# A recommendation tower on one core: where in TensorE's order the second layer of a unit stands

## The chip, the cores and the metric

The kernel runs on one core of a Trainium2 chip. The time is device microseconds of one execution, 362.02 us as the median of three runs of the kernel before (361.9 to 362.1).

## The reference, cut to what matters

Each of 2048 samples has a dense vector and 26 indices into tables of 128-wide rows. The 27 vectors of a sample are multiplied with each other, the 351 products of pairs are put beside the dense vector, and three layers follow, all in float32.

```python
e = stack([tbl_f[ids[:, f]] for f in range(26)], axis=1)        # 2048 x 26 x 128
T = concatenate([r_dense[:, None, :], e], axis=1)               # 2048 x 27 x 128
Z = einsum('bnd,bmd->bnm', T, T)
h = concatenate([Z[:, iu0, iu1], r_dense], axis=1)              # pairs n < m: 2048 x 479
h = maximum(h @ W_top1 + b_top1, 0)                             # 479 -> 512
h = maximum(h @ W_top2 + b_top2, 0)                             # 512 -> 256
y = h @ W_top3                                                  # 256 -> 1
```

## The kernel before

The 2048 samples are cut into 16 tiles of 128, and two tiles (l = 0 and 1) make a unit u of 256 samples: eight units, 0 to 7, and END is 7. Every engine has its own list of work, written out by hand for each unit; semaphores tie the lists together, and each engine takes its list strictly in order.

The vectors of a tile come in two ways. For 16 of the tables GpSimd (POOL) gathers rows by index with one indirect DMA per table and tile (L425), in five rounds; TensorE transposes each round into a PSUM bank (`turn(u, l, r)`, L773) and ScalarE copies it into T (`turn_out`, L625). For the ten small tables the row is found by a product: VectorE compares the unit's indices with 0 to 7 (`compare(u, at)`, L474), which gives one-hot matrices, and TensorE multiplies the table, kept as a high and a low part, with them (`look(u, g)`, L763). The ten tables go in six groups, four of two and then two of one; ScalarE copies a group into T (`look_out`, L617 for two tables, L613 for one). The one-hot matrix has two buffers. Turns and lookups share four PSUM banks.

When T of a tile is whole, TensorE multiplies it with itself in four blocks (`products(u, l, b)`, L790), which alternate between two banks; VectorE copies each block out (`gram_out`, L497) and so frees its bank. Products of tile l = 0 wait until ScalarE has copied out the last turn of the tile and the last lookup of the unit, `look(u, 5)`. SP then stores the products of the unit to DRAM and loads the pairs back in the layout that the first layer wants (`shuffle`). One cycle later TensorE does `layer1` of that unit (16 matmuls, L810), ScalarE the ReLU (`h1_out`, L640), TensorE `layer2` (16 matmuls, L820, into `mlp_ps[:, 0]`) and VectorE the bias, the ReLU and the third layer in one function (`y_out`, L507 and L511).

One cycle of TensorE's loop, for 1 < u < END, is in order: turn(u,1,0); layer2(u-2); products(u,0) in four blocks; turn(u,1,1); look(u+1,0); look(u+1,1); turn(u,1,2); look(u+1,2); layer1(u-1) in three pieces with turn(u,1,3) and turn(u,1,4) between them; products(u,1); turn(u+1,0,0); turn(u+1,0,1); look(u+1,3); turn(u+1,0,2); turn(u+1,0,3); look(u+1,4); turn(u+1,0,4); look(u+1,5). In units 0 and 1 there is no layer2, in unit 0 no layer1 either. Unit 7 has no lookups of a next unit, and its own two layers follow at the end, tile by tile.

VectorE's list in the same cycle: gram_out(u,0); compare(u+1,2) to compare(u+1,5); y_out(u-2); compare(u+1,6) and (u+1,7); dense_out(u,1), the copy of the dense vector; gram_out(u,1); compare(u+1,8) and (u+1,9); compare(u+2,0); dense_out(u+1,0); compare(u+2,1). A compare waits until the lookup two places earlier has been multiplied. `layer2(u)` waits for the ReLUs of layer1(u), and layer1(u+1) for y_out(u), whose bank it writes.

Of the kernel before, what the change touches and what calls it, by code (L numbers as in the profile page):

```python
# [63 lines left out]
def dlrm_tower(nc, r_dense, ids, tables, W1, b1, W2, b2, W3, out):  # L64
# [8 lines left out]
    END = UNITS - 1  # L73
# [31 lines left out]
    with ExitStack() as ctx:  # L105
# [104 lines left out]
        def looks(u):  # L210
            return LOOKS if u else LOOKS_FIRST
# [8 lines left out]
        def split_count(k):  # L220

            return looked.index(k) + 1
# [211 lines left out]
        def _(dve):  # L434
# [13 lines left out]
            def rest(k):  # L448

                i = split_count(k) - 1  # L450
                dve.wait_ge(top_ready, i + 1)
                if k in WHOLE:
                    dve.wait_ge(hi_ready, i + 1)

                for c in range(0, CH, 2):
                    minus = nc.vector.tensor_tensor(tab_lo[:VP, k, c:c + 2], raw[k][:VP, c:c + 2],  # L456
                                                    top[2 if k in WHOLE else i % 2][:VP, c:c + 2], ALU.subtract)
                minus.then_inc(lo_ready, 1)
# [5 lines left out]
            def compare(u, at):  # L464

                k = (looked if u else looked_first)[at]
                if u == 0:
                    dve.wait_ge(ids_relative, k // 2 * 2 + 2)
                else:
                    dve.wait_ge(ids_relative, K * (u + 1))  # L470
                if K * u + at >= 2:
                    dve.wait_ge(hot_looked, K * u + at - 1)
                for c in range(CH):
                    eq = nc.vector.tensor_scalar(hot[:VP, at % 2, c], ids_near[:VP, u % 2, k], float(c), None,  # L474
                                                 ALU.is_equal)
                eq.then_inc(hot_ready, 1)
# [13 lines left out]
            def gram_out(u, l):  # L490
                if u == 0 and l == 0:
                    dve.wait_ge(hi_ready, len(in_turn))
                if u > 0 and l == 0:
                    dve.wait_ge(dots_stored, STORED * u)
                for b, (first, end) in enumerate(pieces(u, l)):
                    dve.wait_ge(gram_done, BLOCKS * (2 * u + l) + b + 1)
                    nc.vector.tensor_copy(gram[:, :, :, l * NI + first:l * NI + end],  # L497
                                          gram_ps[:, b % 2, 0:2 * (end - first) * NV]
                                          .rearrange("p (i s n) -> p s n i", s=2, n=NV)).then_inc(gram_free, 1)

            def y_out(u):

                if u == 0:
                    dve.wait_ge(weights_landed, WEIGHTS)
                dve.wait_ge(l2_done, u + 1)
                sums = mlp_ps[:, 0]
                nc.vector.tensor_tensor(sums, sums, bias2[:].rearrange("p (l f) -> p l f", l=1).to_broadcast([P, 2, F2]),  # L507
                                        ALU.add).then_inc(biased, 1)
                dve.wait_ge(biased, u + 1)
                for l in range(2):  # L510
                    nc.vector.scalar_tensor_tensor(sums[:, l], sums[:, l], 0.0, w3[:], ALU.max, ALU.mult,  # L511
                                                   accum_out=y[:, 2 * u + l:2 * u + l + 1]).then_inc(y_ready, 1)
# [36 lines left out]
            for u in range(END):  # L549
                gram_out(u, 0)  # L550
                for at in range(2, 6):
                    compare(u + 1, at)
                if u > 1:
                    y_out(u - 2)
                if u == 0:
                    dense_out(u, 1)
                    lead(WHOLE[0])
                    compare(u + 1, 6)
                    rest(WHOLE[0])
                else:  # L560
                    compare(u + 1, 6)
                    compare(u + 1, 7)
                    dense_out(u, 1)
                gram_out(u, 1)
                if u == 0:
                    lead(WHOLE[1])
                    compare(u + 1, 7)
                    rest(WHOLE[1])
                compare(u + 1, 8)
                if u == 0:  # L570
                    lead(WHOLE[2])
                compare(u + 1, 9)
                if u == 0:
                    rest(WHOLE[2])
                if u + 2 < UNITS:
                    compare(u + 2, 0)
                dense_out(u + 1, 0)
                if u + 2 < UNITS:
                    compare(u + 2, 1)
            gram_out(END, 0)  # L580
            y_out(END - 2)
            dense_out(END, 1)
            gram_out(END, 1)
            y_out(END - 1)
# [153 lines left out]
        def _(pe):  # L738
# [6 lines left out]
            def look(u, g):  # L745
                bank = take_bank(("look", u, g))
                for k in looks(u)[g]:
                    at, slot = sorted(looks(u)[g]).index(k), (look_count(u, k) - 1) % 2
                    dst = look_ps[:, bank, at * Q:(at + 1) * Q]
                    pe.wait_ge(hot_ready, look_count(u, k))  # L750
                    if u == 0 and k in WHOLE:
                        pe.wait_ge(raw_landed[k], 32)
                        for c in range(CH):
                            mm = pe.matmul(dst, raw[k][:VP, c], hot[:VP, slot, c].bitcast(F32),  # L754
                                           start=(c == 0), stop=(c == CH - 1))
                        mm.then_inc(hot_looked, 1)
                        continue
                    if u <= 1:
                        pe.wait_ge(hi_ready, split_count(k))
                        pe.wait_ge(lo_ready, split_count(k))  # L760
                    for c in range(CH):
                        for half, w in enumerate((tab_hi, tab_lo)):
                            mm = pe.matmul(dst, w[:VP, k, c], hot[:VP, slot, c],  # L763
                                           start=(c == 0 and half == 0), stop=(c == CH - 1 and half == 1))
                    mm.then_inc(hot_looked, 1)

            def turn(u, l, r):
                if r == dense_round:
                    pe.wait_ge(dense_landed[l], 16 * (u + 1))
                pe.wait_ge(rows_landed[l][r], 16 * (len(rounds[r]) - (r == dense_round)) * (u + 1))  # L770
                bank = take_bank(("turn", u, l, r))
                for i, n in enumerate(rounds[r]):
                    mm = pe.transpose(look_ps[:, bank, i * P:(i + 1) * P], rows[:, l, place[n], :], ident[:])  # L773
                mm.then_inc(turned, 1)
# [40 lines left out]
            def layer2(u):  # L815

                pe.wait_ge(h1_ready, F1C * (u + 1))
                for l in range(2):
                    for c in range(F1C):
                        mm = pe.matmul(mlp_ps[:, 0, l], h1[:, c, l * P:(l + 1) * P], w2[:, c],  # L820
                                       start=(c == 0), stop=(c == F1C - 1))
                mm.then_inc(l2_done, 1)
# [67 lines left out]
            pe.wait_ge(ids_t_ready, UNITS)  # L890
            for u in range(END):
                turn(u, 1, 0)
                if u > 1:
                    layer2(u - 2)
                for b in range(BLOCKS):
                    products(u, 0, b)
                turn(u, 1, 1)
                look(u + 1, 0)
                if u > 0:
                    look(u + 1, 1)  # L900
                    turn(u, 1, 2)
                    look(u + 1, 2)
                    layer1(u - 1, 0, 8)
                    turn(u, 1, 3)
                    layer1(u - 1, 8, 12)
                    turn(u, 1, 4)
                    layer1(u - 1, 12, 16)
                else:
                    turn(u, 1, 2)
                    look(u + 1, 1)  # L910
                    turn(u, 1, 3)
                    turn(u, 1, 4)
                    look(u + 1, 2)
                for b in range(BLOCKS):
                    products(u, 1, b)
                turn(u + 1, 0, 0)
                turn(u + 1, 0, 1)
                look(u + 1, 3)
                turn(u + 1, 0, 2)
                turn(u + 1, 0, 3)  # L920
                look(u + 1, 4)
                turn(u + 1, 0, 4)
                look(u + 1, 5)
            turn(END, 1, 0)
            layer2(END - 2)
            for b in range(BLOCKS):
                products(END, 0, b)
            turn(END, 1, 1)
# [41 lines left out]
```

## Time and profile before

| | |
|---|---|
| median of three runs | 362.02 us |
| the profiled run | 363.14 us |
| its span, first to last instruction | 361.3 us |
| mean granted TensorE clock | 0.995 of full speed |
| TensorE matmuls (PE) busy | 341.2 us, 94% |
| weight loads (PEld) busy | 318.8 us, 88% |
| GpSimd (POOL) busy | 255.4 us, 71% |
| VectorE (DVE) busy | 224.6 us, 62% |
| ScalarE (ACT) busy | 173.0 us, 48% |
| share of the chain that ended last | PE 83%, DVE 10%, ACT 3%, issue 2%, DMA 1% |

The profile is of one execution. A row of a timeline gives the start in us from the span's start, the length in us, the engine, the line of the kernel, the operation, what it writes and reads, how many instructions were merged (x), and in brackets the idle time of that engine just before and what ended it. Matmuls are pipelined and their ends are modelled, so the distance from start to start is a better measure of TensorE than the sum of lengths. In the chain of waits a row has only start, length and what was on the chain.

### The profile page before, as it was taken

The numbers are of one execution on the slowest core, as the hardware profiler recorded it, in microseconds if no ns is written. First come the engines' busy times: TensorE is split into PE (matmuls) and PEld (weight loads), VectorE is DVE, ScalarE is ACT, GpSimd is POOL, SyncE is SP. The second block draws the span as 40 slices with busy tenths as digits, with TensorE's granted clock in tenths as the row PEclk, the third lists the DMA queues.
The fourth block names the chain that finished last, engine by engine and source line by source line (L and its number), as shares of the span: only waits on it lengthen the run. The fifth ranks groups of instructions, "written<-read, shape, count | busy, mean of one in ns | idle before, by whom it ended". The sixth has DMA issues, their size and how long they took to land.

```text
span 361.3 us, 9930 instructions
## 1 busy us (share of the span) xinstructions
PE 341.2 (94%) x4044; PEld 318.8 (88%) x4044; DVE 224.6 (62%) x815; ACT 173.0 (48%) x220; POOL 255.4 (71%) x263
## 2 busy tenths in 40 slices
PE   3998699779999999999999999999999999999997
PEld 1897699669989999999989999999989999898896
DVE  3989968796836568384946568374945569344131
ACT  4267736552357424861357424861347523562511
POOL 6777777777777777777777777777777777777000
PEclk9999999899999999999999999999999999999999
DMA  7998242354624621255224621255124521253330
GB/s 205 248 247 224 57 136 61 79 132 120 193 60 116 168 76 51 61 144 164 53 58 113 185 64 53 61 134 176 52 59 103 136 54 52 61 135 94 76 45 19
DMA packets 45878, 39.07 MB, mean 108 GB/s; under 512 B 32930, under 2 KB 39113, under 8 KB 45834
## 3 DMA queue, kind: packets, MB, share of 16 engines
q1 hardware_dynamic: 36014, 21.40, 22.6%
q0 software_dynamic: 8192, 16.79, 18.5%
q8 instruction: 32, 0.52, 0.6%
q10 hardware_dynamic: 1628, 0.25, 0.5%
q14 instruction: 12, 0.10, 0.1%
HBM read 32.40 MB, written 6.02 MB: 106 GB/s over the span
## 4 chain that ended last, share of the span: by engine, by line
PE 83%; DVE 10%; ACT 3%; issue 2%; DMA 1%; SPq 0%; DVEq 0%; ACTq 0%
PE look_ps L763 34%; PE gram_ps L790 15%; PE mlp_ps L810 13%; PE look_ps L773 7%; DVE hot L474 7%; PE mlp_ps L820 7%; PE look_ps L754 3%; DVE tab_lo L456 1%; ACT T L625 1%; PE look_ps L831 1%; PE look_ps L853 1%; DMA ids_all<-in_ids_dram 1%; ACT T L617 1%; ACT T L613 1%; DVE gram L445 1%
## 5 line engine op out<-in xcount | busy, mean ns | idle before, releaser
L425 POOL DMA_INDIRECT rows<-in_tbl_dram,ids_all x240 | 237.3, 989 | 73.1 <-issue 72.2
L474 DVE TENSOR_SCALAR hot<-ids_near 125x256 fp32r<-125x256 f16 x640 | 148.6, 304 | 42.0 <-PE look_ps L763 32.4
L763 PE MATMUL look_ps<-hot,tab_hi 125*128 125x256 f32 x616 | 154.0, 290 | 8.4 <-DVE hot L474 4.9
L763 PE MATMUL look_ps<-hot,tab_lo 125*128 125x256 f32 x616 | 149.7, 283 | 0.0
L763 PEld LDWEIGHTS look_ps<-hot,tab_hi 125*128 125x128 f32 x616 | 117.6, 191 | 11.6 <-issue 4.4
L763 PEld LDWEIGHTS look_ps<-hot,tab_lo 125*128 125x128 f32 x616 | 117.9, 191 | 0.1
L625 ACT COPY T<-look_ps 128x384 f32<-128x384 f32 (+1 forms) x80 | 84.0, 1097 | 56.5 <-PE look_ps L773 56.5
L617 ACT COPY T<-look_ps 128x512 f32<-128x512 f32 x32 | 38.6, 1207 | 79.6 <-PE look_ps L763 79.6
L497 DVE COPY gram<-gram_ps 128x486 f32<-128x486 f32 (+1 forms) x64 | 38.7, 608 | 40.5 <-PE gram_ps L790 40.1
L790 PEld LDWEIGHTS gram_ps<-T 128*54 128x54 f32 x2048 | 55.1, 132 | 8.4 <-issue 4.0
L790 PE MATMUL gram_ps<-T 128*54 128x54 f32 x2048 | 57.5, 217 | 3.1 <-DVE gram L497 2.0
L810 PE MATMUL mlp_ps<-pairs,w 117*128 117x256 f32 x168 | 41.0, 379 | 0.0
L773 PE MATMUL look_ps<-ident,rows 128*128 128x128 f32 x272 | 41.0, 276 | 0.0
L773 PEld LDWEIGHTS look_ps<-ident,rows 128*128 128x128 f32 x272 | 31.3, 141 | 2.5
L810 PEld LDWEIGHTS mlp_ps<-pairs,w 117*128 117x128 f32 x168 | 30.1, 190 | 3.3
L487 DVE COPY dense<-T 128x128 f32<-128x128 f32 x16 | 4.7, 294 | 36.7 <-ACT T L625 36.7
L640 ACT ACTIVATE h<-mlp_ps,bias 128x128 f32<-128x128 f32 x56 | 16.2, 379 | 20.9 <-PE mlp_ps L810 20.9
L820 PE MATMUL mlp_ps<-w,h 128*128 128x256 f32 x112 | 25.4, 380 | 0.0
L820 PEld LDWEIGHTS mlp_ps<-w,h 128*128 128x128 f32 x112 | 20.7, 190 | 2.6
L425 POOL DMA_INDIRECT rows<-in_tbl_dram,ids_first x16 | 17.3, 1084 | 5.8 <-issue 4.6
L602 ACT ACTIVATE ids_near<-ids_near,minus_row 125x2560 f16<-125x2560 f16 x7 | 17.1, 2439 | 0.0
L810 PE MATMUL mlp_ps<-dense,w 128*128 128x256 f32 x56 | 16.7, 379 | 0.0
(74 smaller groups left out, 139.9 us busy)
## 6 DMA issues: line engine op xcount, KB each, us to landing
dots<-gram SPq DMA_DIRECT2D x28, 182.2 KB
ids_near<-ids_rows SPq DMA_DIRECT2D x7, 640.0 KB
rows<-in_tbl_dram,ids_all POOLq DMA_INDIRECT x240
T<-in_tbl_dram SPq DMA_DIRECT2D x5, 448.0 KB
pairs<-dots SPq DMA_DIRECT2D x14, 117.0 KB
rows<-in_r_dense_dram SPq DMA_DIRECT2D x16, 64.0 KB
gram<-in_tbl_dram SPq DMA_DIRECT2D x2, 448.0 KB
pairs<-dots SPq DMA_DIRECT2D x7, 104.0 KB
```

The source lines that it names most:

```text
L425: pool.indirect_dma_start(rows[:, t % 2, place[n], :], None, tables[n - 1], bass.IndirectOffsetOnAxis(ap=index[:, n - 1:n].bitcast(U32), a ...
L474: eq = nc.vector.tensor_scalar(hot[:VP, at % 2, c], ids_near[:VP, u % 2, k], float(c), None, ALU.is_equal)
L497: nc.vector.tensor_copy(gram[:, :, :, l * NI + first:l * NI + end], gram_ps[:, b % 2, 0:2 * (end - first) * NV] .rearrange("p (i s n) -> p ...
L602: nc.scalar.activation(ids_near[:VP, u % 2], ids_near[:VP, u % 2], ACT.Identity, bias=minus_row[:VP]).then_inc(ids_relative, K)
L617: nc.scalar.copy(T_unit(u)[:, :, :, n0:n1 + 1:n1 - n0].rearrange("p l q n -> p n l q"), src.rearrange("p (n l q) -> p n l q", n=2, l=2)).t ...
L625: nc.scalar.copy(T_tile(u, l)[:, :, n:n + cnt].rearrange("p q n -> p n q"), look_ps[:, bank_of(("turn", u, l, r)), 0:cnt * P].rearrange("p ...
L640: relu = nc.scalar.activation(by_sample[:, g], by_pair[:, g], ACT.Relu, bias=bias1[:, f:f + 1])
L763: mm = pe.matmul(dst, w[:VP, k, c], hot[:VP, slot, c], start=(c == 0 and half == 0), stop=(c == CH - 1 and half == 1))
L773: mm = pe.transpose(look_ps[:, bank, i * P:(i + 1) * P], rows[:, l, place[n], :], ident[:])
L790: mm = pe.matmul(gram_ps[64 * g:64 * g + 2 * NV, b % 2, at:at + 2 * NV], src[:, g, i], src[:, g, i], start=True, stop=True)
L810: mm = pe.matmul(mlp_ps[:, f * 2 // F1C, f % 2], w1[:kk, c, f * P:(f + 1) * P], rhs, start=(c == 0), stop=(c == PC))
L820: mm = pe.matmul(mlp_ps[:, 0, l], h1[:, c, l * P:(l + 1) * P], w2[:, c], start=(c == 0), stop=(c == F1C - 1))
```

## The change

layer2 of a unit moves forward by half a cycle. Instead of layer2(u-2) behind turn(u,1,0), in front of products(u,0), TensorE does layer2(u-1) in the second half of the cycle, between look(u+1,3) and turn(u+1,0,2), for u from 1 to 6. VectorE's y_out moves with it: from between compare(u+1,5) and compare(u+1,6) to between compare(u+1,9) and compare(u+2,0). layer2(6) and the two layers of unit 7 stay at the end; layer2(5) leaves the end part for the loop. layer1 stays where it was, and no instruction is added or taken out.

```diff
@@ VectorE, for u in range(END) @@
                 for at in range(2, 6):
                     compare(u + 1, at)
-                if u > 1:
-                    y_out(u - 2)
                 if u == 0:
                     dense_out(u, 1)
@@
                 compare(u + 1, 9)
                 if u == 0:
                     rest(WHOLE[2])
+                else:
+                    y_out(u - 1)
                 if u + 2 < UNITS:
                     compare(u + 2, 0)
                 dense_out(u + 1, 0)
                 if u + 2 < UNITS:
                     compare(u + 2, 1)
             gram_out(END, 0)
-            y_out(END - 2)
             dense_out(END, 1)
@@ TensorE, for u in range(END) @@
                 turn(u, 1, 0)
-                if u > 1:
-                    layer2(u - 2)
                 for b in range(BLOCKS):
                     products(u, 0, b)
@@
                 look(u + 1, 3)
+                if u > 0:
+                    layer2(u - 1)
                 turn(u + 1, 0, 2)
                 turn(u + 1, 0, 3)
                 look(u + 1, 4)
                 turn(u + 1, 0, 4)
                 look(u + 1, 5)
             turn(END, 1, 0)
-            layer2(END - 2)
             for b in range(BLOCKS):
                 products(END, 0, b)
```

## Rows read from the trace of the kernel before

**Rows 1.** The page: busy us by engine, and one costliest group (busy, mean ns).

```profile
PE 341.2 (94%) x4044; PEld 318.8 (88%) x4044; DVE 224.6 (62%) x815; ACT 173.0 (48%) x220; POOL 255.4 (71%) x263
...
L763 PE MATMUL look_ps<-hot,tab_lo 125*128 125x256 f32 x616 | 149.7, 283 | 0.0
```

**Rows 2.** The chain of waits (start, length, what), unit 4 and its second half.

```profile
202.17 3.46 PE mlp_ps L820 x16
...
234.00 3.83 PE look_ps L763 x32
237.84 0.77 PE look_ps L773 x7
238.60 1.92 PE look_ps L763 x16
```

**Rows 3.** Busy time by stretch: window, length, PE, PEld, DVE, ACT, POOL, granted clock, DMA.

```profile
160.00:201.60 41.60, 41.34 (x507) 39.13 (x506) 26.15 (x99) 20.52 (x26) 31.85 (x33) 1.00 0.38 98
```

**Rows 4.** Timeline, unit 4, from turn(4,1,0) to turn(4,1,1), with its layer2.

```profile
201.68 0.49 PE L773 MATMUL look_ps<-ident,rows 128*128 128x128 f32 x3
201.88 0.67 ACT L613 COPY T<-look_ps 128x256 f32<-128x256 f32 x1 [0.55 <-PE look_ps L763]
...
202.01 3.62 PE L820 MATMUL mlp_ps<-w,h 128*128 128x256 f32 x16
...
205.56 3.49 PE L790 MATMUL gram_ps<-T 128*54 128x54 f32 x128
...
208.98 0.66 PE L773 MATMUL look_ps<-ident,rows 128*128 128x128 f32 x4
```

**Rows 5.** Timeline, unit 1, the same place, which has no layer2.

```profile
81.85 0.49 PE L773 MATMUL look_ps<-ident,rows 128*128 128x128 f32 x3
...
82.05 0.67 ACT L613 COPY T<-look_ps 128x256 f32<-128x256 f32 x1 [2.54 <-PE look_ps L763]
...
82.12 1.84 DVE L474 TENSOR_SCALAR hot<-ids_near 125x256 fp32r<-125x256 f16 x8 [0.55 <-PE look_ps L763]
...
82.81 3.62 PE L790 MATMUL gram_ps<-T 128*54 128x54 f32 x128 [0.47 <-ACT T L613]
...
83.88 0.49 DVE L497 COPY gram<-gram_ps 128x324 f32<-128x324 f32 x1
...
86.36 0.66 PE L773 MATMUL look_ps<-ident,rows 128*128 128x128 f32 x4
```

**Rows 6.** Timeline, unit 6, VectorE's compare behind the last lookup.

```profile
283.85 2.05 DVE L474 TENSOR_SCALAR hot<-ids_near 125x256 fp32r<-125x256 f16 x8 [0.21 <-PE look_ps L763]
```

**Rows 7.** Timeline, unit 7, turn(7,1,0) and turn(7,1,1).

```profile
324.58 0.49 PE L773 MATMUL look_ps<-ident,rows 128*128 128x128 f32 x3
...
331.88 0.66 PE L773 MATMUL look_ps<-ident,rows 128*128 128x128 f32 x4
```

**Rows 8.** Timeline, ScalarE, the last ReLUs of layer1(3) in unit 4's cycle.

```profile
229.76 1.15 ACT L640 ACTIVATE h<-mlp_ps,bias 128x128 f32<-128x128 f32 x4 [0.81 <-PE mlp_ps L810]
```

**Rows 9.** Timeline, VectorE, y_out(5), its first and last instruction.

```profile
332.57 0.69 DVE L507 TENSOR_TENSOR mlp_ps<-mlp_ps,bias 128x512 f32<-128x512 f32 x1
...
334.03 0.14 DVE L511 DVE_READ_ACCUMULATOR mlp_ps<-mlp_ps,w 128x1 f32 x1
```

**Rows 10.** Timeline, turn(4,0,4) and the dense load on SP's queue.

```profile
199.43 0.49 PE L773 MATMUL look_ps<-ident,rows 128*128 128x128 f32 x3
...
203.82 0.36 SPq L318 DMA_DIRECT2D rows<-in_r_dense_dram  x1
```

**Rows 11.** Timeline, the last gather and the turn that reads its rows.

```profile
334.17 0.94 POOL L425 DMA_INDIRECT rows<-in_tbl_dram,ids_all  x1 [0.31 <-issue]
...
339.19 0.49 PE L773 MATMUL look_ps<-ident,rows 128*128 128x128 f32 x3
```

**Rows 12.** Busy time by stretch, two waits of the start (columns as in rows 3).

```profile
64.30:67.70 3.40, 2.93 (x64) 2.94 (x66) 1.59 (x4) 1.07 (x1) 2.66 (x3) 0.58 0.39 100
...
77.50:79.90 2.40, 0.23 (x3) 0.07 (x1) 1.95 (x8) 2.00 (x3) 1.79 (x3) 1.00 0.72 169
```

## The prediction

> **What bounds the kernel now.** I read the page's engine line first: TensorE is busy for 341.2 of 361.3 us, far ahead of every other engine [rows 1]. The chain of waits agrees: in a steady stretch it is TensorE after TensorE with no other engine between, and the second layer stands on it like everything else, 3.46 us for its 16 matmuls [rows 2]. Third, the busy time by stretch: from 160.0 to 201.6 us, about one cycle of the loop, TensorE is idle for 41.60 - 41.34 = 0.26 us [rows 3]. So the kernel is a queue of TensorE work in a hand-written order. Moving work that stays on TensorE changes the time in two ways only: by what the moved piece was covering at its old place, and by what it covers at its new one.
>
> **The old place.** Before the change layer2(u-2) stands between turn(u,1,0) and products(u,0,0). These products read all of tile (u,0), so they wait until ScalarE has copied out the last lookup, look(u,5). The reader should look at unit 4 [rows 4]. The turn starts at 201.68; the copy of that lookup (L613) runs from 201.88 for 0.67, to 202.55; TensorE is in layer2 from 202.01 and starts the products at 205.56, three microseconds after the copy was done. The next turn starts at 208.98. From turn to turn that is 208.98 - 201.68 = 7.30 us with the second layer inside.
>
> The same trace holds the place without its second layer, since layer2 runs only for u > 1. In unit 1 [rows 5] the turn starts at 81.85, the copy ends at 82.05 + 0.67 = 82.72 and the products start at 82.81, with TensorE shown idle for 0.47 ahead of them on account of that copy. The products also take longer: VectorE is in compare(2,1) from 82.12, which stands ahead of gram_out(1,0) in its queue, so the first bank is read out only from 83.88 and the third block of products waits for it. The next turn starts at 86.36, so from turn to turn it is 4.51 us. Taking layer2 out of this place therefore frees 7.30 - 4.51 = 2.79 us and not its full 3.46. Unit 1 has the same instructions in the same queues here as units 2 to 7 will have, so I take it as the price.
>
> Two corrections. The compare there takes 1.84 in unit 1 [rows 5] but 2.05 in unit 6 [rows 6], and gram_out starts behind it; of the units 2 to 6 two (5 and 6) show the longer one, so there I add 0.2. Unit 7 has no compare behind its last lookup, so its products do not stretch: in unit 4 they take 208.98 - 205.56 = 3.42 to the next turn [rows 4], in unit 1 86.36 - 82.81 = 3.55 [rows 5], which is 0.13 less. At both ends unit 7 has the shape of unit 4: 331.88 - 324.58 = 7.30 [rows 7].
>
> **The new place.** Layer2(u-1) goes between look(u+1,3) and turn(u+1,0,2). Today TensorE goes from one to the other without a break: 234.00 + 3.83 = 237.83 for the lookup, the turns at 237.84 for 0.77, the next lookup at 238.60 [rows 2]. There is nothing to cover, so the layer costs its full length, 3.46 [rows 2]. At its old place 0.09 more passes: 205.56 - 202.01 = 3.55 [rows 4]. I take 3.46, which is the chain's pitch, and keep 0.09 for the range.
>
> **The sum.** Net per unit 3.46 - 2.79 = +0.67. Six second layers move (units 0 to 5), and the places that lose their cover are in front of the products of units 2 to 7. Units 2 to 4: 3 x 0.67 = 2.01. Units 5 and 6: 2 x 0.87 = 1.74. Unit 7: 0.67 - 0.13 = 0.54. Together 4.3 us. Nothing is taken out: the same matmuls, copies and DMAs run, in another order. The bounds from the same rows are 6 x 0.54 = 3.2 us (gram_out late nowhere) and 6 x (0.87 + 0.09) = 5.8 us (late everywhere, and 0.09 lost behind the layer).
>
> **What I cost at nothing, and what hides it.** Layer2's own wait is for the ReLUs of layer1: the last of them are over at 229.76 + 1.15 = 230.91 [rows 8], while the layer would be reached at 237.84 [rows 2], 6.9 us later. If they were late, the turns, their copies and the lookups would queue behind it. On VectorE y_out moves behind compare(u+1,9) and waits there for layer2, with compare(u+2,0) queued behind it. Layer2 would end at 237.84 + 3.46 = 241.30; y_out takes from 332.57 to 334.03 + 0.14, 1.60 us [rows 9], so to 242.9. Compare(u+2,0) waits anyway for look(u+1,4), which ends 0.77 + 1.92 us [rows 2] after layer2, at 243.99: 1.1 us to spare. At its old place y_out stood in front of compare(u+1,6), which is not wanted until look(u+1,3) half a cycle later, so its removal gives nothing. On SP the dense load waits for turn(u+1,0,4), which comes 3.46 us later after the products than now: in unit 4 that turn starts at 199.43 and the load is issued at 203.82, behind the pair loads [rows 10]; 199.43 + 3.46 + 0.49 = 203.38, so SP is not held up. On POOL the gathers run on with 0.3 us of issue between them and wait for no turn; the last is over at 334.17 + 0.94 = 335.11 and its turn starts at 339.19 [rows 11], so a later turn only adds room.
>
> **Where the Trainium skill bears on the size.** What the exposed stall consists of is mainly the 0.67 us copy [rows 4, 5]. The Trainium skill, ScalarE: Activation LUTs, section "Rules for kernel authors", budgets about 0.3 us for an activation plus about 0.83 ns an element. By it the 128x256 copy would be an estimated 0.51 us and the sum about 1 us smaller. The trace disagrees by 0.16 us a copy, and the measured duration decides.
>
> **How it goes on the clock.** The profiled run took 363.14 us, 1.84 more than its span of 361.3, and the median of the runs is 362.02, 0.3% below it. On the profiled run the sum gives 367.4; on the median, 362.02 + 4.3 = 366.3. A difference of 0.3% on 4.3 us is nothing.
>
> **Rivals.** *Absorbed.* If TensorE were paced by the gathers, a stall ahead of the products would only shorten a wait for rows: 362.0 us. POOL is the second longest engine and has no pause, which speaks for it; but TensorE reaches the last gathered rows 4 us after their gather is over [rows 11] and is idle for 0.26 us in a cycle [rows 3], so there is no such wait to shorten.
> *Faster: the new place covers a hidden wait.* The sum turns negative if, for each unit, TensorE waits for over 0.67 us between look(u+1,3) and turn(u+1,0,2) or just behind them, where layer2 would fill it. The profile models the ends of matmuls: a lookup's are shown 0.28 us long [rows 1] at a pitch of 3.83 / 32 = 0.12 [rows 2], so each of four changes of work there could hide 0.16. With the 0.26 shown [rows 3] that is 0.9 at most, a gain of 0.23 a unit, 1.4 in all: 360.6 us. Against it: the starts follow each other without a break [rows 2].
> *Slower by more: VectorE's queue.* If y_out came so late that it pushed back compare(u+2,0), its 1.60 [rows 9] would come on the path in up to five units, 8 us: 374 us. It begins to cost once layer2's result is over 1.1 us later than worked out above.
> *Slower by more: the clock.* In this trace the granted clock fell to a mean of 0.58 from 64.3 to 67.7 us, in the start-up, and stayed at 1.00 around the 2.2 us wait at 77.5 to 79.9 [rows 12]. A fall to the lower level (1.2 GHz) costs half of the 3.4 us; in six units it would be 6 x 1.7 = 10 us, 376 us. The new stalls are under half a microsecond each, which speaks against it. The Trainium skill, TensorE: Matmul & The Clock Gate, section "A second HAM failure mode: psum-queue depth-cycling", tells of short TensorE pauses between groups of matmuls, in every iteration, that make the clock swing. By that rule this rival would be the outcome; the row at 77.5 to 79.9 bears it out so far not at all.
>
> **How the numbers follow.** The forecast gets 0.86: its price is read from the same place of the same program without the layer. Absorbed 0.05, faster 0.03, VectorE's queue 0.03, the clock 0.03. The predicted time is the forecast's, 366.3. The range takes in its bounds, 365.2 and 367.8, and 0.2 below for the spread of the runs: 365.0 to 367.8; the four rivals outside it hold 0.14. A measurement of this kernel can tell about 0.2% (0.7 us) from no change. Slower 0.86 + 0.03 + 0.03 = 0.92, same 0.05, faster 0.03.
>
> **What would show it.** Right: in units 2 to 7 the products (L790) start behind a ScalarE copy (L613), with TensorE idle about half a microsecond there on its account; turn to turn 4.5 us; layer2 (L820) at its new place 3.46 us with no idle time on either side; y_out over before look(u+1,4) is. Wrong: a turn-to-turn distance under 3.9 us (then the lost cover is cheap), idle TensorE ahead of lookups on account of L474 beyond what is there now, a granted clock below 1.00 after 70 us, or waits elsewhere in the cycle that shrink by as much.

## The result, and the profile after

The changed kernel takes 366.17 us (median, 365.87 to 366.76) where the kernel before, measured beside it, takes 362.06. The ratio is 1.0117 with a 95% interval of 1.0104 to 1.0130: it is slower by 4.1 us, and 366.3 had been predicted. Ratios below are to the kernel before, with their 95% interval in brackets.

In the changed kernel the numbers of ScalarE's and TensorE's lines are one lower: turn is L772 (was L773), lookup L762, products L789, layer2 L819, the copies L612 and L624. The page of the changed kernel, to be read beside [rows 1]:

```profile
span 364.6 us, 9930 instructions
...
PE 342.3 (94%) x4044; PEld 319.4 (88%) x4044; DVE 225.9 (62%) x815; ACT 174.9 (48%) x220; POOL 254.2 (70%) x263
```

The number of instructions is the same on every engine, and TensorE's busy time is 1.1 us more. What is new stands among the waits (engine and line, for whom; us in total, times, longest); the kernel before has ScalarE's copy as TensorE's releaser there only for units 0 and 1:

```profile
PE gram_ps L789 <- ACT T L612: 3.5, 8, 0.5
```

The timeline of unit 4 at the old place, which looked like [rows 4] and now looks like [rows 5]:

```profile
205.81 0.49 PE L772 MATMUL look_ps<-ident,rows 128*128 128x128 f32 x3
...
206.01 0.67 ACT L612 COPY T<-look_ps 128x256 f32<-128x256 f32 x1 [0.75 <-PE look_ps L762]
206.09 1.83 DVE L474 TENSOR_SCALAR hot<-ids_near 125x256 fp32r<-125x256 f16 x8 [0.23 <-PE look_ps L762]
...
206.78 3.61 PE L789 MATMUL gram_ps<-T 128*54 128x54 f32 x128 [0.47 <-ACT T L612]
207.84 1.20 DVE L497 COPY gram<-gram_ps 128x324 f32<-128x324 f32 x2
...
210.31 0.66 PE L772 MATMUL look_ps<-ident,rows 128*128 128x128 f32 x4
```

The copy ends at 206.01 + 0.67 = 206.68 and the products start at 206.78, after 0.47 us of idle TensorE; VectorE's first read-out waits behind the compare until 207.84. From turn to turn it is 210.31 - 205.81 = 4.50 us, with 4.51 in unit 1 of the kernel before. In the chain of waits (start, length, what) the copy is now a link of its own, and the layer stands at its new place without a gap on either side:

```profile
193.76 3.83 PE look_ps L762 x32
197.60 3.46 PE mlp_ps L819 x16
201.05 0.76 PE look_ps L772 x7
201.81 1.92 PE look_ps L762 x16
203.73 0.33 PE look_ps L772 x3
204.06 1.93 PE look_ps L762 x16
205.99 0.02 issue
206.01 0.67 ACT T L612
206.69 0.09 issue
206.78 3.61 PE gram_ps L789 x128
```

From turn to turn the units 2 to 7 take 4.49, 4.58, 4.50, 4.89, 4.49 and 4.37 us, 27.32 together, where six times 7.30 stood before: 16.48 freed, against 6 x 3.46 = 20.76 paid at the new place, so 4.28 us. The profiled spans differ by less, 364.6 - 361.3 = 3.3, because the start-up of this one execution was quicker: turn(1,1,1) starts at 85.65 after the change and at 86.36 before [rows 5]. From that turn to the end it is 278.95 against 274.94, 4.0 us. That falls 0.3 us short of 4.28. What has shrunk is the wait for a compare between look(u+1,0) and look(u+1,1): from the start of the one to the start of the other, units 1 to 6 together take 25.62 us after the change and 26.03 before, 0.4 less, of which 0.15 in unit 1, ahead of the first layer that moved.

### The profile page after: what moved, and what is told of

The parts are those of the page before. It is cut to its first block, busy times and chain, and to the rows that moved or that the text cites. A ratio compares the mean times of both kernels' runs of the same rounds, so it can differ in the third digit from the quotient of the medians.

```text
span 364.6 us, 9930 instructions
## 1 busy us (share of the span) xinstructions
PE 342.3 (94%) x4044; PEld 319.4 (88%) x4044; DVE 225.9 (62%) x815; ACT 174.9 (48%) x220; POOL 254.2 (70%) x263
## 4 chain that ended last, share of the span: by engine, by line
PE 81%; DVE 11%; ACT 4%; issue 2%; DMA 1%; SPq 0%; DVEq 0%; ACTq 0%
PE look_ps L762 34%; PE gram_ps L789 14%; PE mlp_ps L809 13%; DVE hot L474 8%; PE mlp_ps L819 7%; PE look_ps L772 7%; PE look_ps L753 3%; DVE tab_lo L456 1%; ACT T L624 1%; ACT T L612 1%; PE look_ps L830 1%; PE look_ps L852 1%; DMA ids_all<-in_ids_dram 1%; ACT T L616 1%; DVE gram L445 1%
## 5 line engine op out<-in xcount | busy, mean ns | idle before, releaser
L762 PE MATMUL look_ps<-hot,tab_hi 125*128 125x256 f32 x616 | 154.7, 291 | 7.9 <-DVE hot L474 4.3
L762 PE MATMUL look_ps<-hot,tab_lo 125*128 125x256 f32 x616 | 150.4, 283 | 0.0
L762 PEld LDWEIGHTS look_ps<-hot,tab_hi 125*128 125x128 f32 x616 | 117.9, 191 | 11.0 <-issue 4.2
L762 PEld LDWEIGHTS look_ps<-hot,tab_lo 125*128 125x128 f32 x616 | 118.2, 192 | 0.1
L624 ACT COPY T<-look_ps 128x384 f32<-128x384 f32 (+1 forms) x80 | 83.4, 1090 | 55.0 <-PE look_ps L772 55.0
L789 PEld LDWEIGHTS gram_ps<-T 128*54 128x54 f32 x2048 | 54.2, 130 | 11.3 <-ACT T L612 5.3
L789 PE MATMUL gram_ps<-T 128*54 128x54 f32 x2048 | 56.9, 215 | 6.0 <-ACT T L612 3.5
L772 PE MATMUL look_ps<-ident,rows 128*128 128x128 f32 x272 | 41.4, 277 | 0.0
L772 PEld LDWEIGHTS look_ps<-ident,rows 128*128 128x128 f32 x272 | 31.7, 141 | 3.0
L819 PE MATMUL mlp_ps<-w,h 128*128 128x256 f32 x112 | 25.4, 380 | 0.0
L819 PEld LDWEIGHTS mlp_ps<-w,h 128*128 128x128 f32 x112 | 20.7, 190 | 2.6
```

Source lines behind the costliest of these rows:

```text
L624: nc.scalar.copy(T_tile(u, l)[:, :, n:n + cnt].rearrange("p q n -> p n q"), look_ps[:, bank_of(("turn", u, l, r)), 0:cnt * P].rearrange("p ...
L762: mm = pe.matmul(dst, w[:VP, k, c], hot[:VP, slot, c], start=(c == 0 and half == 0), stop=(c == CH - 1 and half == 1))
L789: mm = pe.matmul(gram_ps[64 * g:64 * g + 2 * NV, b % 2, at:at + 2 * NV], src[:, g, i], src[:, g, i], start=True, stop=True)
```

## The experiments

In each comparison the kernel before ran beside the others on the same chip; its medians there are 361.91 (experiments 1 to 4), 361.97 (5 to 8) and 362.03 (9 and 10).

**1. TensorE's part of the change alone.** VectorE's y_out goes back to its old place.

```diff
                     compare(u + 1, at)
+                if u > 1:
+                    y_out(u - 2)
@@
-                else:
-                    y_out(u - 1)
@@
             gram_out(END, 0)
+            y_out(END - 2)
```

> The changed kernel with VectorE's y_out back at its old place, between compare(u+1,5) and compare(u+1,6); only TensorE's layer2 is moved. Theory (the products lost their cover): the loss is all TensorE's, 366.2 us as in the changed kernel, turn to turn 4.5 us in units 2 to 7. Rival (y_out at its new place, waiting in front of compare(u+2,0), holds VectorE up): back to about 362.1 us. If y_out carries a part, a time between.

Measured: 366.76 us, ratio 1.0125 (1.0100 to 1.0149). The loss is all there without VectorE's part. VectorE's move costs nothing and gives nothing that this can tell.

**2. The cover taken away without the half cycle.** layer2(u-2) goes just behind products and turn(u,1,1), two steps later than before, in unit 7 too.

```diff
                 turn(u, 1, 0)
-                if u > 1:
-                    layer2(u - 2)
                 for b in range(BLOCKS):
                     products(u, 0, b)
                 turn(u, 1, 1)
+                if u > 1:
+                    layer2(u - 2)
```

> The kernel before with layer2(u-2) put just behind products(u,0) and turn(u,1,1), in the same half of the cycle; nothing is moved by half a cycle and y_out stays. Theory (lost cover): the products stand bare as in the changed kernel, so the whole loss is there, 366.2 us, between 365.2 and 367.0. Rival (the loss comes from the place in the second half, between the third and the fourth group of lookups): 362.1 us.

Measured: 367.51 us, ratio 1.0144 (1.0118 to 1.0171), somewhat over the range that was expected. Its waits show the same stall as the changed kernel's:

```profile
PE gram_ps L790 <- ACT T L613: 3.8, 8, 0.5
```

So the loss does not need the new place, since this kernel never goes there; leaving the old one is enough. Of the 1.3 us that it takes over the changed kernel, its trace shows 0.9 in the same stretch: from turn to turn the units 2 to 7 take 28.22 us together, with 27.32 in the changed kernel, as the products last longer. Why they do was not tried.

**3. Half of the layer stays.** The 8 matmuls of l = 0 go to the change's new place, the 8 of l = 1 stay where they were. VectorE's y_out stays at its old place as well.

```diff
-            def layer2(u):
+            def layer2(u, halves=(0, 1)):
@@
                 turn(u, 1, 0)
                 if u > 1:
-                    layer2(u - 2)
+                    layer2(u - 2, (1,))
@@
                 look(u + 1, 3)
+                if u > 0:
+                    layer2(u - 1, (0,))
                 turn(u + 1, 0, 2)
```

> Each layer2 is cut in two: the 8 matmuls of tile l = 0 at the change's new place, the 8 of l = 1 at the old place; y_out stays at the old place. Theory (lost cover): 8 matmuls are 1.73 us, more than the 0.5 us that the copy and the 0.7 us that gram_out leave open, so the loss is gone, 362.1 us within 0.5. Rival (the cost goes with the work moved into the second half): half of the loss, 364.1 us.

Measured: 362.04 us, ratio 0.9996 (0.9979 to 1.0012). Half of the work was moved and none of the loss came with it. In its trace the units 2 to 7 take 5.57 us from turn to turn, which is 7.30 less the 1.73 us of the 8 matmuls that left, and TensorE does not wait for the copy. The loss does not go with the work moved but with the cover: 1.73 us of matmuls are enough for it.

**4. The other half where TensorE waits for a compare.** The l = 0 half stays in front of the products, the l = 1 half goes between look(u+1,0) and look(u+1,1). In unit 7, which has no lookups of a next unit, the layer stays whole in front of the products.

```diff
                 if u > 1:
-                    layer2(u - 2)
+                    layer2(u - 2, (0,))
@@
                 if u > 0:
+                    if u > 1:
+                        layer2(u - 2, (1,))
                     look(u + 1, 1)
```

> The kernel before with layer2(u-2) cut in two: 8 matmuls stay in front of products(u,0), 8 go between look(u+1,0) and look(u+1,1), where TensorE waits 0.33 us a cycle for a compare. Theory (cover is worth what TensorE would wait, and 8 matmuls are enough at either place): up to 6 x 0.33 = 2 us faster than before in five units or six, 360.3 us, between 359.9 and 361.5. Rival (the loss goes with how much of layer2 leaves the old place): 364 us.

Measured: 361.14 us, ratio 0.9970 (0.9954 to 0.9987), faster than both kernels, by about half of what was hoped for. turn(4,1,1), turn(6,1,1) and turn(7,1,0) in its timeline:

```profile
206.64 0.66 PE L773 MATMUL look_ps<-ident,rows 128*128 128x128 f32 x4
...
287.37 0.66 PE L773 MATMUL look_ps<-ident,rows 128*128 128x128 f32 x4
...
323.19 0.55 PE L773 MATMUL look_ps<-ident,rows 128*128 128x128 f32 x3 [0.87 <-DMA rows<-in_tbl_dram,ids_all]
```

A cycle now takes (287.37 - 206.64) / 2 = 40.37 us; before it was (331.88 - 208.98) / 3 = 40.97 [rows 4, 7]. These are the cycles with the largest gain: from turn(2,1,1) to turn(6,1,1) a cycle takes 40.42 us against 40.90, so 0.48 less, where the kernel before shows 0.20 to 0.33 us of idle TensorE for this wait. So the wait for the compare was worth more than the idle time that the profile shows for it. But near the end TensorE, now ahead, meets a new wait of 0.87 us: the gathered rows of turn(7,1,0).

**5. The changed kernel with another cover.** turn(u,1,1) goes ahead of the products.

```diff
                 turn(u, 1, 0)
+                turn(u, 1, 1)
                 for b in range(BLOCKS):
                     products(u, 0, b)
-                turn(u, 1, 1)
```

> The changed kernel with turn(u,1,1) put ahead of products(u,0), so that 7 transposes and not 3 stand between the last lookup and the products. Theory (the products wait for ScalarE's copy, 0.47 us of idle TensorE in each unit): the turn's 0.41 us fill that idle time in all eight units, 366.2 - 8 x 0.41 = 362.9 us, between 362.5 and 364.0. Rival (the idle time is not what sets the end, or moves behind the turn): 366.2 us.

Measured: 363.77 us, ratio 1.0035 (1.0017 to 1.0052): 2.4 us of the 4.1 come back by the medians and 3.0 by the ratios. Six units at 0.41 make 2.5 and eight make 3.3, so whether units 0 and 1 gave theirs as well can't be told. Its trace shows no wait for ScalarE's copy in front of the products. Four transposes, which have nothing to do with the second layer, give back about what they last.

**6 and 7. The copy made longer, after and before the change.** One more copy of the same block into scratch, ahead of the real one, in units 2 to 7. The edit is the same in both kernels.

```diff
                 if len(ks) == 1:
+                    if g == len(looks(u)) - 1 and u > 1:
+                        nc.scalar.copy(extra[:], src[:, 0:Q])
                     nc.scalar.copy(T_unit(u)[:, :, :, n0], ...
```

> The changed kernel with a second copy of the same 128x256 block, into a scratch tile, ahead of ScalarE's copy of the last lookup in units 2 to 7; nothing else is changed. It stands in for a copy about twice as long. Theory (this copy is on the path now): six times its length of 0.5 to 0.7 us, less the 0.1 to 0.2 that gram_out costs anyway, so 2 to 3.5 us more than the changed kernel, 368.2 to 369.7 us. Rival (the products wait for something else): no more than 0.5 us on 366.2.

> The kernel before with the same second copy in units 2 to 7. Theory: layer2 covers it, as the copy is over three microseconds before the products start, so 362.1 us within 0.5. Rival (ScalarE's time counts wherever it falls): as much more as in the changed kernel, 2 to 3.5 us.

Measured: 367.11 us (ratio 1.0138, 1.0107 to 1.0169) for the changed kernel, 362.57 (1.0012, 0.9991 to 1.0032) for the kernel before. The first missed what was expected. The dose was smaller than assumed: in the trace the scratch copy starts at 163.95 and the real one at 164.22, so it adds 0.27 us and not 0.5 to 0.7; less the 0.12 of gram_out, six times, that makes 0.9, and 0.94 is what the time rose by over the changed kernel. A difference that small says little by itself, so the dose was raised.

**9 and 10. Four extra copies.** The same edit with four copies, in half precision.

```diff
+                        for i in range(4):
+                            nc.scalar.copy(extra[:, i], src[:, 0:Q])
```

> The changed kernel with four extra copies of the 128x256 block into scratch, half as wide in bytes, ahead of ScalarE's copy of the last lookup in units 2 to 7. One extra copy has shown a pitch of 0.27 us, so the wait grows by 1.08 us in each of six units, less the 0.12 that the products lost to gram_out and lose no more. Theory (the copy is on the path): 6 x 0.96 = 5.8 us more than the changed kernel, 372.0 us, between 371.0 and 373.0. Rival (the wait has another cause): 367 us.

> The kernel before with the same four extra copies. Theory: layer2 covers them, as the copy is over 3.0 us before the products start and grows by 1.08: no change, 362.0 us within 0.6. Rival (extra ScalarE work costs by itself): 5.8 us more, 367.8 us, or at least the 0.6 us of the single copy times four, 364.4 us.

Measured: 372.05 us (1.0274, 1.0243 to 1.0305) and 362.54 (1.0008, 0.9986 to 1.0030). The same 1.07 us a unit (207.91 to 208.98 below) cost 5.9 us in the changed kernel and nothing that can be told in the kernel before. The timeline of the changed kernel with four copies, unit 4 (products are L793 here):

```profile
207.72 0.49 PE L776 MATMUL look_ps<-ident,rows 128*128 128x128 f32 x3
207.91 1.20 ACT L615 CAST extra<-look_ps 128x256 f16<-128x256 f32 x4 [0.75 <-PE look_ps L766]
...
208.98 0.71 ACT L616 COPY T<-look_ps 128x256 f32<-128x256 f32 x1
...
209.78 3.48 PE L793 MATMUL gram_ps<-T 128*54 128x54 f32 x128 [1.57 <-ACT T L616]
```

And of the kernel before with four copies (products L794, layer2 L824):

```profile
199.24 0.49 PE L777 MATMUL look_ps<-ident,rows 128*128 128x128 f32 x3
199.44 1.20 ACT L616 CAST extra<-look_ps 128x256 f16<-128x256 f32 x4 [0.54 <-PE look_ps L767]
...
199.57 3.62 PE L824 MATMUL mlp_ps<-w,h 128*128 128x256 f32 x16
200.50 0.71 ACT L617 COPY T<-look_ps 128x256 f32<-128x256 f32 x1
...
203.12 3.49 PE L794 MATMUL gram_ps<-T 128*54 128x54 f32 x128
```

In the first TensorE is idle for 1.57 us, with 0.47 without the extra copies; in the second it is in layer2 all the while, and the copy is done at 201.21, 1.9 us before the products.

**8. Both covers, where half the layer also fills the compare's wait.** Experiment 4 with turn(u,1,1) ahead of the products as well, in units 0 to 6.

```diff
                 turn(u, 1, 0)
+                turn(u, 1, 1)
                 if u > 1:
                     layer2(u - 2, (0,))
                 for b in range(BLOCKS):
                     products(u, 0, b)
-                turn(u, 1, 1)
```

> The kernel with layer2(u-2) in two halves, one in front of the products and one between look(u+1,0) and look(u+1,1), and turn(u,1,1) put ahead of products(u,0) as well. Theory: the halves save 0.3 us a unit in five units, and the turn fills the 0.47 us of idle TensorE that units 0 and 1, which have no layer2, always had: 0.8 us more, so 362.0 - 1.4 - 0.8 = 359.8 us, between 359.3 and 361.0. Rival (idle time in the first units is made up later): as with the halves alone, 361.1 us.

Measured: 363.44 us, ratio 1.0034 (1.0015 to 1.0053). Both theories missed: it is slower than before. The trace names a third thing:

```profile
120.79 0.66 PE L773 MATMUL look_ps<-ident,rows 128*128 128x128 f32 x4 [1.83 <-DMA rows<-in_tbl_dram,ids_all]
...
161.89 0.65 PE L773 MATMUL look_ps<-ident,rows 128*128 128x128 f32 x4 [0.45 <-DMA rows<-in_tbl_dram,ids_all]
...
244.14 0.66 PE L773 MATMUL look_ps<-ident,rows 128*128 128x128 f32 x4 [0.83 <-DMA rows<-in_tbl_dram,ids_all]
```

turn(u,1,1) needs its rows over 5 us sooner than at its old place, and there POOL has not gathered them yet. The same edit did no harm in experiment 5, where the cycle is longer. The three waits add up to 3.1 us, which is most of the distance from 359.8 to 363.4; that they are all of it was not tried. On this run's page POOL's gathers hold 26% of the chain that ended last, where the kernel before has none of POOL on it.

## Why the prediction was right, and where it was not

The old place. This is the step that carried the number, and the experiments bear it out one by one: the loss comes without VectorE's part (1), without the half cycle (2), not when half the layer stays (3), and it grows with the copy in the changed kernel and not measurably in the kernel before (9, 10). The price read from unit 1 held: 4.51 us from turn to turn there, 4.49 to 4.58 in four of the six units.

The two corrections. Unit 7 took 4.37 and 4.38 had been worked out. Of units 5 and 6, to which the long compare was ascribed, unit 5 took 4.89 and unit 6 4.49; this term put 2 x 0.2 us on two units where one took 0.38. And what is late in unit 5 is not a long compare behind the last lookup. That one takes 1.88 us there, but it starts 0.62 us after the turn at 247.32, where unit 4 has 206.09 - 205.81 = 0.28; the compare ahead of it was the long one (timeline of unit 5):

```profile
245.35 2.02 DVE L474 TENSOR_SCALAR hot<-ids_near 125x256 fp32r<-125x256 f16 x8 [1.14 <-PE look_ps L762]
...
247.94 1.88 DVE L474 TENSOR_SCALAR hot<-ids_near 125x256 fp32r<-125x256 f16 x8 [0.39 <-PE look_ps L762]
249.74 0.99 DVE L497 COPY gram<-gram_ps 128x324 f32<-128x324 f32 x2
```

Unit 3 has a compare of 2.02 us in the same position and its next one starts in time, so what made this one late stays open. The length of a compare was read from one execution, and it did not stay with its unit. That the sum came out is in this part luck, because the misses cancel: 4.28 by the trace for 4.3.

The new place. The layer costs its 3.46 us there, and the 0.09 kept for the range did not appear: lookup, layer and turns follow each other in the chain with no gap.

What bounds the kernel. That the chain is TensorE after TensorE with no other engine between was read too smoothly. Once in a cycle it passes through VectorE, behind look(u+1,0) (chain of the kernel before, unit 4):

```profile
209.63 1.93 PE look_ps L763 x16
...
211.66 2.01 DVE hot L474 x8
213.66 0.14 issue
213.80 4.07 PE look_ps L763 x32
```

The 0.26 us of idle TensorE in [rows 3] is this wait in unit 3. It did not spoil the sum, as both kernels have it and it changed by 0.4 us in all; it is the wait that experiment 4 filled.

What was costed at nothing. VectorE's y_out ends at 202.56 + 0.14 = 202.70 and the compare behind it starts at 203.84, after 1.14 us of waiting for the lookup:

```profile
202.56 0.14 DVE L511 DVE_READ_ACCUMULATOR mlp_ps<-mlp_ps,w 128x1 f32 x1
203.84 1.82 DVE L474 TENSOR_SCALAR hot<-ids_near 125x256 fp32r<-125x256 f16 x8 [1.14 <-PE look_ps L762]
```

That is the 1.1 us to spare of the working. So the rival of VectorE's queue did not come; experiment 1 says the same by the time.

The size of the stall. The copy on the path takes 0.67 us in the changed kernel as it did before. By the budget in the Trainium skill, ScalarE: Activation LUTs, section "Rules for kernel authors", the estimate for it is 0.51 us, and the trace does not agree. That budget is for an activation with a bias operand, which this copy does not have.

The clock. In the changed kernel the granted clock is 0.89 in a stretch of the start-up and 1.00 in the cycles, with the new pauses in them (columns as in [rows 3]):

```profile
70.00:85.00 15.00, 12.22 (x168) 11.30 (x170) 12.53 (x46) 6.78 (x8) 11.34 (x13) 0.89 0.52 130
...
160.00:201.60 41.60, 40.85 (x502) 38.52 (x500) 25.66 (x96) 20.40 (x26) 31.55 (x34) 1.00 0.37 99
```

TensorE is idle for 0.75 us here where it was 0.26 [rows 3]. One sign that the prediction gave for being wrong did show: a granted clock below 1.00 after 70 us. In this execution the fall of the start-up comes later than in [rows 12], 0.76 from 78 to 80 us and 0.50 from 80 to 82, behind a wait of 2.1 us for VectorE (L456) that ends at 77.89. In the kernel before, the same wait left the clock at 1.00, and the prediction had counted that against the rival. Both falls come before the first layer that moved, and from 86 us to the end the changed kernel is at 1.00, so the rival did not come. The kernel with four copies, with pauses of 1.57 us in each of six cycles, is at 1.00 from 85 us on too; its page, in 40 slices, where 9 stands for 0.9 or more:

```profile
PEclk9999999989999999999999999999999999999999
```

The Trainium skill, TensorE: Matmul & The Clock Gate, section "A second HAM failure mode: psum-queue depth-cycling", tells of a kernel in which frequent short pauses of TensorE between groups of matmuls made the clock swing; no run here shows it.

The rival of the gathers was priced as one that absorbs the loss, and it was rightly given little: TensorE had room before it. What the prediction did not say is how little room there is the other way. It named 4 us at the last turn; experiments 4 and 8 met the gathers as soon as TensorE ran ahead or one turn was moved up.

## What to carry to other kernels

Work that a saturated engine has to do anyway is not free to move: look at what it hides where it stands, and price the bare place from a stretch of the same trace that lacks it, such as a first loop pass. Only as much cover is needed as the wait is long; here 8 of 16 matmuls did, and the rest could go to a second wait. Before such a wait is removed, see how far ahead the next engine is, for its pace is what comes next.

## What was not expected of the hardware

The wait for the compare is shown as 0.20 to 0.33 us of idle TensorE a cycle, but filling it shortened the cycle by 0.48 us (40.90 to 40.42 from unit 2 to unit 6). In unit 4 of the kernel before it is shown as 0.33:

```profile
209.39 0.36 PE L763 MATMUL look_ps<-hot,tab_hi 125*128 125x256 f32 x1
...
213.80 0.36 PE L763 MATMUL look_ps<-hot,tab_hi 125*128 125x256 f32 x1 [0.33 <-DVE hot L474]
...
217.71 0.60 PE L773 MATMUL look_ps<-ident,rows 128*128 128x128 f32 x4
```

From start to start the 32 matmuls ahead of the wait take 213.80 - 209.39 = 4.41 us and the 32 behind it 217.71 - 213.80 = 3.91, so the wait costs 0.50. The difference of 0.17 is about what a lookup's matmul is drawn too long, 0.28 us at a pitch of 0.12: idle time in the profile is less than what a wait costs.

A ScalarE copy of 128x256 from PSUM into scratch takes 0.37 us (0.27 from its start to the next one's), and the copy of the same block into T, whose elements lie 27 apart, takes 0.67 (both in the trace of experiment 6). Whether it is the distance between the elements was not tried by itself.
